# Rotary products of q and k taken straight from PSUM on VectorE, their addition on GpSimd

## The diff under test

ScalarE's copy `raw` is gone. VectorE forms both products, cosine and sine, from the PSUM banks themselves, first k's bank, then q's, while ScalarE squares the other bank; the two engines hand the banks over by semaphores, and TensorE projects k first. GpSimd adds the two products. In VectorE's program the scaling by `rn` of step n-1 stands at the head of step n, and the four products follow it, ahead of the maximum (`mx`) of step n-2.

```diff
-                pool.wait_ge(raw_done, n + 1)
-                pool.wait_ge(tab_done, l + 1)
-                need(pool, add_done, n)
-                pool.tensor_tensor(qs_.rearrange("p (a h) d -> p a h d", a=2),
-                                   raw.rearrange("p (a h) d -> p a h d", a=2),
-                                   tab[:, l % 2, 2 * j + 1, :].rearrange("p (a o d) -> p a o d", a=2, o=1)
-                                   .broadcast_to([P, 2, HH, D]),
-                                   ALU.mult).then_inc(sin_done, 1)
+                pool.wait_ge(cos_done, 2 * n + 2)
+                pool.wait_ge(sin_done, 2 * n + 2)
+                pool.tensor_tensor(qc.rearrange("p h (t f) -> p h t f", t=2),
+                                   qc.rearrange("p h (t f) -> p h t f", t=2),
+                                   qs_.rearrange("p h (t f) -> p h t f", t=2)[:, :, ::-1, :],
+                                   ALU.add).then_inc(add_done, 1)
...
-                    act.wait_ge(proj_done, n + 1)
-                    need(act, sin_done, n)
-                    need(act, cos_done, n)
-                    nc.scalar.activation(raw.rearrange("p h d -> p (h d)"), QK.rearrange("p a n -> p (a n)"),
-                                         ACT.Copy).then_inc(raw_done, 1)
+                    act.wait_ge(proj_done, 2 * n + 2)
                     need(act, red_done, n)
-                    nc.scalar.activation(sq.rearrange("p h d -> p (h d)"), QK.rearrange("p a n -> p (a n)"),
-                                         ACT.Square).then_inc(sq_done, 1)
+                    nc.scalar.activation(sq[:, 0:HH, :].rearrange("p h d -> p (h d)"), QK[:, 0, :], ACT.Square).then_inc(sq_done, 1)
+                    act.wait_ge(sin_done, 2 * n + 1)
+                    nc.scalar.activation(sq[:, HH:2 * HH, :].rearrange("p h d -> p (h d)"), QK[:, 1, :], ACT.Square).then_inc(sq_done, 1)
                 if n < N:
 
                     act.wait_ge(v_done, n + 1)
-                    need(act, pv_done, n - 2)
+                    if n >= 3:
+                        act.wait_ge(vwin_in[(n - 3) % 2], landed(n - 3))
...
+                m, m2, m3 = n - 1, n - 2, n - 3
+                if 0 <= m < N:
+
+                    dve.wait_ge(rn_done, m + 1)
+                    dve.wait_ge(add_done, m + 1)
+                    need(dve, qt_done, m)
+                    nc.vector.tensor_tensor(qkr[:], qc, rn[:].unsqueeze(2).broadcast_to([P, 2 * HH, D]),
+                                            ALU.mult).then_inc(norm_done, 1)
                 ff(n, 0)
+                if n < N:
+
+                    dve.wait_ge(tab_done, l + 1)
+                    need(dve, norm_done, n)
+                    rows = tab[:, l % 2, 2 * j:2 * j + 2, :]
+                    for i in (1, 0):
+                        dve.wait_ge(proj_done, 2 * n + 2 - i)
+                        if i == 0:
+                            dve.wait_ge(sq_done, 2 * n + 1)
+                        own = slice(i * HH, (i + 1) * HH)
+                        nc.vector.tensor_tensor(qc[:, own, :], QK[:, i, :].rearrange("p (h d) -> p h d", d=D),
+                                                rows[:, 0:1, i * D:(i + 1) * D].broadcast_to([P, HH, D]),
+                                                ALU.mult).then_inc(cos_done, 1)
+                        nc.vector.tensor_tensor(qs_[:, own, :], QK[:, i, :].rearrange("p (h d) -> p h d", d=D),
+                                                rows[:, 1:2, i * D:(i + 1) * D].broadcast_to([P, HH, D]),
+                                                ALU.mult).then_inc(sin_done, 1)
...
-                    dve.wait_ge(sq_done, n + 1)
+                    dve.wait_ge(sq_done, 2 * n + 2)
                     need(dve, clamp_done, n)
                     nc.vector.tensor_reduce(ss[:], sq, AX.X, ALU.add).then_inc(red_done, 1)
                 if 0 <= m2 < N:
...
                     need(dve, o_done, m2)
                     nc.vector.reciprocal(rl[:], lsum[:]).then_inc(rl_done, 1)
                 ff(n, 1)
-                if n < N:
-
-                    dve.wait_ge(raw_done, n + 1)
-                    dve.wait_ge(tab_done, l + 1)
-                    need(dve, norm_done, n)
-                    nc.vector.tensor_tensor(qc.rearrange("p (a h) d -> p a h d", a=2),
-                                            raw.rearrange("p (a h) d -> p a h d", a=2),
-                                            tab[:, l % 2, 2 * j, :].rearrange("p (a o d) -> p a o d", a=2, o=1)
-                                            .broadcast_to([P, 2, HH, D]),
-                                            ALU.mult).then_inc(cos_done, 1)
-                    dve.wait_ge(cos_done, n + 1)
-                    dve.wait_ge(sin_done, n + 1)
-                    nc.vector.tensor_tensor(qc.rearrange("p h (t f) -> p h t f", t=2),
-                                            qc.rearrange("p h (t f) -> p h t f", t=2),
-                                            qs_.rearrange("p h (t f) -> p h t f", t=2)[:, :, ::-1, :],
-                                            ALU.add).then_inc(add_done, 1)
                 ff(n, 2)
-                if n < N:
-
-                    dve.wait_ge(rn_done, n + 1)
-                    dve.wait_ge(add_done, n + 1)
-                    need(dve, qt_done, n)
-                    nc.vector.tensor_tensor(qkr[:], qc, rn[:].unsqueeze(2).broadcast_to([P, 2 * HH, D]),
-                                            ALU.mult).then_inc(norm_done, 1)
...
-                    need(pe, raw_done, n)
-                    need(pe, sq_done, n)
+                    need(pe, sin_done, 2 * n)
+                    need(pe, sq_done, 2 * n)
                     at = PAD + j * P
-                    for i in range(2):
-                        last = nc.tensor.matmul(QK[:, i, :], stream[:, batch(b, at, P)],
-                                                wqkv[:, i * INNER + hf * 512:i * INNER + hf * 512 + 512], start=True, stop=True)
-                    last.then_inc(proj_done, 1)
+                    for i in (1, 0):
+                        nc.tensor.matmul(QK[:, i, :], stream[:, batch(b, at, P)],
+                                                wqkv[:, i * INNER + hf * 512:i * INNER + hf * 512 + 512], start=True, stop=True).then_inc(proj_done, 1)
```

More of the change, by code:

```diff
@@ L187, in build @@
         heads_qk = sb("heads_qk", [P, 4 * 2 * HH * D])
-        sq, raw, qc, qs_ = (heads_qk[:, i * 2 * HH * D:(i + 1) * 2 * HH * D].rearrange("p (h d) -> p h d", d=D)
+        sq, _, qc, qs_ = (heads_qk[:, i * 2 * HH * D:(i + 1) * 2 * HH * D].rearrange("p (h d) -> p h d", d=D)
                               for i in range(4))
@@ L238, in build @@
         back1_done, stream_in = sem("back1_done"), sem("stream_in")
-        proj_done, v_done, raw_done, sq_done, v_copied = sem("proj_done"), sem("v_done"), sem("raw_done"), sem("sq_done"), sem("v_copied")
+        proj_done, v_done, sq_done, v_copied = sem("proj_done"), sem("v_done"), sem("sq_done"), sem("v_copied")
         vwin_in = (sem("vwin_in_even"), sem("vwin_in_odd"))
@@ L385, in make_table @@
                 pool.wait_ge(consts_in, 16 * N_CONST)
-                need(pool, cos_done, (l - 1) * PER_LAYER)
-                need(pool, sin_done, (l - 1) * PER_LAYER)
+                need(pool, cos_done, 2 * (l - 1) * PER_LAYER)
+                need(pool, sin_done, 2 * (l - 1) * PER_LAYER)
                 pool.tensor_tensor(tab[:, l % 2], rot[:], qks[:].unsqueeze(1).broadcast_to([P, NT * 2, 2 * D]),
@@ L742, in step @@
                 l, b, it, u, hf, j = unit_of(n)
-                m2, m3 = n - 2, n - 3
-                ff(n, 0)
+                m, m2, m3 = n - 1, n - 2, n - 3
[5 more added lines that the diff above has]
+                                            ALU.mult).then_inc(norm_done, 1)
+                ff(n, 0)
+                if n < N:
[13 more added lines that the diff above has]
+                                                ALU.mult).then_inc(sin_done, 1)
                 if 0 <= m2 < N:
```

## The program it belongs to

```python
qkv = x @ Wqkv
q, k, v = jnp.split(qkv, 3, -1)                # 16 heads of 64 each
q = l2norm(q) * qs
k = l2norm(k) * ksc
q = q * cos * scale + rotate_half(q) * sin * scale
k = k * cos * inv + rotate_half(k) * sin * inv
out = local_attention(q, k, v)                 # windows of 32, each sees itself and the one before
...
return out @ Wo
```

## The kernel as it stood

| | |
|---|---|
| time, median of 3 runs | 4180.22 us (4179.77 to 4182.61) |
| profiled execution | 4181.26 us, span 4179.4 us |
| TensorE busy | 3803.0 us (91%) |
| VectorE busy | 3519.3 us (84%) |
| ScalarE busy | 2965.8 us (71%) |
| GpSimd busy | 2272.7 us (54%) |

### One profiled run, no edit

How to read it: one execution, slowest core, us unless ns; L and a number is a source line. 1 busy time by engine, 2 the same in 40 slices (tenths; PEclk the granted TensorE clock), 3 DMA queues, 4 the chain that set the end, 5 groups by cost and what they waited for, 6 DMA issues and landing times.

```text
span 4179.4 us, 104655 instructions
## 1 busy us (share of the span) xinstructions
PE 3803.0 (91%) x39020; PEld 2307.4 (55%) x39020; DVE 3519.3 (84%) x4720; ACT 2965.8 (71%) x4841; POOL 2272.7 (54%) x1242
## 2 busy tenths in 40 slices
PE   6878769999999999999999999999999999999995
PEld 3434335555556555565555555555655555555553
DVE  5666659889889888889888898888898888889885
ACT  3444447777777777777777777777777777777773
POOL 1000046666666666666666666666666666666662
PEclk9999989999999999999999999999999999999997
DMA  2000002222222222222222322222222222222221
GB/s 64 3 5 3 3 23 60 58 57 57 64 71 63 56 59 57 73 67 56 58 57 56 80 60 57 58 56 68 72 58 57 56 58 76 64 56 57 57 56 35
DMA packets 282819, 224.92 MB, mean 54 GB/s; under 512 B 68342, under 2 KB 275828, under 8 KB 282356
## 3 DMA queue, kind: packets, MB, share of 16 engines
q1 hardware_dynamic: 282356, 218.70, 20.7%
HBM read 21.33 MB, written 2.10 MB: 6 GB/s over the span
## 4 chain that ended last, share of the span: by engine, by line
issue 35%; PE 26%; POOL 21%; DVE 11%; ACT 7%; POOLq 0%; ACTq 0%; DVEq 0%
POOL rn L415 11%; POOL heads_qk L404 9%; PE banks L1066 8%; PE banks L1087 5%; PE banks L883 4%; PE banks L1072 4%; ACT kT L560 3%; PE banks L1126 3%; DVE mx L748 2%; PE banks L1099 2%; DVE sm L752 2%; ACT banks L550 2%; DVE heads_qk L787 1%; DVE heads_qk L780 1%; DVE qkr L797 1%
## 5 line engine op out<-in xcount | busy, mean ns | idle before, releaser
L404 POOL TENSOR_TENSOR heads_qk<-heads_qk,tab 128x1024 f32<-128x1024 f32 x384 | 951.0, 2476 | 619.3 <-ACT heads_qk L529 619.0
L415 POOL TENSOR_TENSOR rn<-cl,neghalf 128x16 f32<-128x16 f32 x384 | 1126.6, 2934 | 32.0
L1066 PE MATMUL banks<-wqkv,stream 128*128 128x512 f32 x1536 | 729.1, 597 | 1.8 <-ACT stream L474 1.3
L529 ACT ACTIVATE heads_qk<-banks 128x1024 f32<-128x1024 f32 x384 | 394.5, 1027 | 316.4 <-PE banks L1066 312.2
L797 DVE TENSOR_TENSOR qkr<-heads_qk,rn 128x1024 f32<-128x1024 f32 x384 | 483.0, 1258 | 58.3 <-POOL rn L415 53.9
L787 DVE TENSOR_TENSOR heads_qk<-heads_qk 128x1024 f32<-128x1024 f32 x384 | 470.4, 1225 | 15.4 <-POOL heads_qk L404 2.3
L538 ACT ACTIVATE vn<-banks 128x512 f32<-128x512 f32 x384 | 229.5, 598 | 349.8 <-PE banks L1099 349.8
L883 PEld LDWEIGHTS banks<-ident,qkr 128*128 128x128 f32 x3072 | 354.7, 141 | 219.6 <-issue 185.5
L766 DVE TENSOR_REDUCE ss<-heads_qk 128x16 f32<-128x1024 f32 x384 | 464.4, 1209 | 8.0 <-ACT heads_qk L532 8.0
L780 DVE TENSOR_TENSOR heads_qk<-heads_qk,tab 128x1024 f32<-128x1024 f32 x384 | 466.3, 1214 | 0.8 <-issue 0.8
L748 DVE TENSOR_REDUCE mx<-banks 128x8 f32<-128x512 f32 x384 | 265.2, 691 | 234.3 <-PE banks L1087 231.3
(11 more groups left out here) (135 smaller groups left out, 7012.0 us busy)
## 6 DMA issues: line engine op xcount, KB each, us to landing
p_vwin<-vn SPq DMA_DIRECT2D x1536, 64.0 KB, 2.1
qv<-vn SPq DMA_DIRECT2D x768, 64.0 KB, 2.1
qv<-vn SPq DMA_DIRECT2D x1344, 32.0 KB, 1.9
wqkv<-in_L_ffn_Wqkv_dram SPq DMA_DIRECT2D x12, 768.0 KB, 5.2
wo<-in_L_ffn_Wo_dram SPq DMA_DIRECT2D x6, 512.0 KB, 4.3
xin<-in_L_attn_x_dram SPq DMA_DIRECT2D x8, 256.0 KB, 2.9
w<-in_L_ffn_W_dram SPq DMA_DIRECT2D x6, 341.0 KB, 3.8
out_dram<-y SPq DMA_DIRECT2D x4, 256.0 KB, 2.3
```

The source lines that it names most:

```text
L404: pool.tensor_tensor(qs_.rearrange("p (a h) d -> p a h d", a=2), raw.rearrange("p (a h) d -> p a h d", a=2), tab[:, l % 2, 2 * j + 1, :].r ...
L415: pool.tensor_tensor(rn[:], cl[:], neghalf[:], ALU.pow).then_inc(rn_done, 1)
L1066: last = nc.tensor.matmul(QK[:, i, :], stream[:, batch(b, at, P)], wqkv[:, i * INNER + hf * 512:i * INNER + hf * 512 + 512], start=True, s ...
```

## Forecast, written ahead of the run

The loop through VectorE and GpSimd's root was taken to bound the kernel: 2.6 us of products less 0.61 and 0.25 us gives 1.75 us per step, times 384 about 670 us, so 4180 becomes 4850 us (4730 to 4950).

## On the chip

New time over old: 1.1608, so slower.

The changed kernel takes 4858.28 us (median of 4 runs, 4852.07 to 4865.04) against 4181.41 us for the kernel before in the same series: a ratio of 1.1608, 95% interval 1.1587 to 1.1629. It is 677 us slower.

A forecast was written before the change was run, and what follows sets the result against it.

The forecast's parts named there:

- The loop: VectorE's sums, GpSimd's clamp and root, VectorE's scaling and older steps' work: claimed to set the step's pitch, closed without slack.
- The products, 2.6 us: VectorE's four products from PSUM between scaling and maximum: claimed to add about 2.6 us per step, from 0.68 us each.
- The wait for scores, 0.61 us given back: VectorE's wait ahead of the maximum: claimed to go, 234.3 us over 384 steps, as scores are ready earlier.
- Feed-forward work that now fits under the root, 0.25 us: Feed-forward products on VectorE that lengthened the work under the root: claimed to fit now, about 0.25 us back, an estimate.
- the sum: Products less the two amounts given back: claimed 1.75 us more per step, times 384 about 670 us.
- The addition on GpSimd, forecast as free: Addition moved from VectorE to GpSimd: claimed to end before VectorE's sums do and so cost nothing.
- The way it might have been faster: GpSimd's root at 1.0 in place of 2.93 us: 1.9 us less per turn, about 4110 us; chance of faster 0.03.

## Looking back

### Why the prediction was right

It had forecast 4850 us, between 4730 and 4950; 4858.28 us were measured.

**The main cause.** In every step VectorE sums the squares of q and k, GpSimd clamps the sums and raises them to the power -1/2 (2.93 us), and VectorE scales q and k by this root, then takes the maximum, the subtraction and the attention output of older steps, and comes to the next sums. This is a closed loop. The change put four products from PSUM into it, between the scaling and the maximum, and took the old cosine product and the addition away from underneath the root, where they had cost nothing. VectorE's busy time hardly moved (3519.3 to 3527.3 us); its wait for the root went from 58.3 to 896.6 us. With the products cut to half their heads, and all hand-overs left as they were, the kernel took 4417.70 us, 441 us less, where the shortening of their starts by 1.07 us per step gives 411 us: their length counts one for one. The means of the steps between 1500 and 2500 us of the two traces show the same: from the scaling's start to the maximum's the time went from 2.32 to 4.43 us and from the root's end to the next scaling from 0.37 to 0.03, while from the maximum to the end of the sums (3.14 and 3.13) and from there to the root's end (3.35 and 3.35) it stayed. So the step grew only in the piece that the four products stand in, which also holds the waits for scores and for the variance.

**The loop, and what bounds it.** The forecast named this loop from the timeline of one step. It held, and place alone carries a price: in the kernel before, the cosine product moved from under the root to between scaling and maximum, with GpSimd's sine product cut short so that the two did not meet, gave 4425.91 us, 242 us more than the 4183.78 us of the kernel before in that series. Part of these 242 us is a wait of 137.4 us for ScalarE's copy, which the moved product reads; the changed kernel, without the copy, waits 26.0 us ahead of its products.

**The products, 2.6 us.** They took 2.40 us from the first start to the maximum's start, each starting 0.60 us after the last, and 0.1 us passes between the end of the scaling and the first of them. 2.5 us in all, 0.1 less than set.

**The wait for scores, 0.61 us given back.** This is VectorE's wait ahead of the maximum. It fell from 234.3 to 3.3 us over 384 steps: 0.60 us.

**Feed-forward work that now fits under the root, 0.25 us.** Between 1500 and 2500 us of the trace, the scaling started 0.37 us after the root's end in the mean before (109 steps), and 0.03 us after it in the changed kernel (92 steps): 0.34 us given back, 0.09 more than the estimate.

**What the sum left out.** VectorE's wait for a variance from TensorE, in one step of eight, grew from 11.4 to 106.2 us, 0.25 us per step. In the steps with a variance, between 1500 and 2500 us, TensorE's projection of q and k ended 0.36 us ahead of the scaling's start before the change and 1.51 us behind it after, and the variance that follows it 1.35 and 3.46 us behind; the squares that the variance is taken from end as early as before, 2.2 us ahead. So the sum is 2.5 - 0.60 - 0.34 + 0.25 = 1.81 us per step. Between the first and the last scaling the step went from 9.152 to 10.907 us ((4097.9 - 592.7) / 383 and (4780.1 - 602.7) / 383), 1.755 us longer, against 1.75 forecast: the left-out wait and the terms that were set too high and too low about cancel, so that the forecast met the measured step this closely is partly luck; the mechanism is not. 1.755 times 383 are 672 us. Of the 683 us between the two profiled spans 10 more lie ahead of the first scaling (592.7 and 602.7 us), where nothing was changed; in the kernels that were run it started between 590 and 603 us.

**The addition on GpSimd, forecast as free.** It was: cut to one of 16 heads it left the time at 4857.39 us. It was free by 0.63 us only, and the chain of waits went through it with 16% of the span, which would have misled.

**The way it might have been faster,** a root that runs shorter with VectorE quiet beside it: it took 2.93 us in the mean before and after.

**What remains open.** The order of VectorE's work is not the whole loss. With the sums ahead of the maximum and the addition back on VectorE under the root, the wait for the root was down to 37.9 us, and the kernel still took 4754.00 us: there VectorE had 474 us more to do and waited 199.9 us ahead of the products for squares and projections, which come late because the maximum does (the copies of k and the projection stand behind it). TensorE's granted clock was 0.953 there, and its share in these waits was not separated. Whether another order could hold the products from PSUM without loss was not tried.

### What to carry to other kernels

An instruction of a busy engine is free while that engine would wait anyway; before moving it, find the loop through the engines and see whether the new place is inside it. Here equal work on VectorE, moved out from under a 2.93 us root, cost 677 us, and no gain is to be seen from 306 us less work for ScalarE (2965.8 to 2659.8 us busy): its copy was not in the loop, and the one large wait that shrank, for scores, shrank as much in the kernel that kept the copy and had only its cosine product moved, with a short sine product (to 5.5 us, against 3.3). Where two lines end within 0.63 us of each other, the chain of waits may follow the one that does not matter: cut it short and look.

### What the hardware showed that was not expected

VectorE's and GpSimd's products hold each other up when both read all their operands from SBUF. This was seen in the kernel before with its cosine product moved to between scaling and maximum, where the two products start together. The one that starts second is longer by most of the time that the other still runs: in one step 3.41 us in place of 2.37 for GpSimd's 128x1024 product, in another 2.23 in place of 1.23 us for VectorE's; and with GpSimd's cut to two heads VectorE's mean fell from 1.93 to 1.26 us. The Trainium skill, "SBUF — State Buffer", section "Who interferes with whom", says that a VectorE instruction with two SBUF inputs contends with a GpSimd instruction that reads SBUF; its section "SBUF: two separate sides" adds that the one that starts first holds the port they share for the whole instruction, and the other is blocked. These lengths agree. They do not agree for every GpSimd instruction: the root of the kernel before reads SBUF too, and between 1500 and 2500 us 97 cosine products and 80 additions ran wholly underneath it at 1.21 and 1.23 us in the mean, while 12 additions with no root beside them took 1.23 us as well, and each root there took 2.93 us. Here the rule of the Trainium skill differs from the measurement, and the measurement decides. The products of the changed kernel, with one operand in PSUM, took 0.68 us, but in the step of 2018 us GpSimd stood idle beside them, so they show nothing on this.

TensorE's granted clock fell from 0.985 in the mean before to 0.955 after, while its busy share fell from 91% to 83%. The two do not go together in every kernel: with the cosine product moved and the full sine product it was 0.943 at 84%. In the changed kernel two stretches with the four matmuls of one projection, which took 2.89 us from 2036.60 and 1.88 us from 2047.98 (us, then busy time and count by engine, granted clock, share and rate of DMA):

```profile
2036.60:2039.40 2.80, 2.80 (x6) 1.27 (x6) 0.99 (x1) 1.65 (x4) 1.78 (x1) 0.64 0.33 82
...
2047.90:2050.00 2.10, 2.10 (x8) 1.04 (x7) 0.00 (x0) 1.17 (x4) 2.10 (x1) 1.00 0.24 63
```

In the first the granted clock is 0.64, so for most of it TensorE ran at 1.2 GHz, half of its 2.4. In the 6 us ahead of it TensorE had stood idle for 0.73, 1.34 and, last, 1.12 us, waiting for ScalarE's copy of k; in the 4 us ahead of the second, at full clock, for 1.34 and 0.68 us. The slow projection, 1 us longer than the other, stands ahead of the variance that VectorE then waited 1.54 us for. So in this step the clock is part of that wait; how much of the 95 us it makes was not measured. It is not the main part of the 677 us: of VectorE's waits that TensorE ends, the one for scores is down to 3.3 us and the one for the projection ahead of the products is 4.2 us.
